# Gated cross-attention and routed experts on one core: row scatters of a batch in four steps ahead of the step's scatter-add, attention woven one step sooner, table counts in two steps, warm-up products removed

## The diff under test

The 16 row scatters of batches 1 and 2 are issued in four steps of four, where they had six steps of two or three; those of batch 1 begin in step 0 and not 1. In each step GpSimd issues them ahead of the scatter-add of that step and behind the copy of the row ids (`index`), where they stood behind both. `AT` and `CNT` fall by one, so attention, routing and counting of batches 2 and 3 stand one step sooner. The counting on VectorE is cut into two parts in consecutive steps, with the turn of the table and the copies of it one step later relative to the count; padding moves accordingly. The 20 products of ones, 512 columns wide, ahead of TensorE's first work are dropped.

```diff
-    AT = {2: 2, 3: 17}
-    CNT = {1: 1, 2: 15, 3: 30}
+    AT = {2: 1, 3: 16}
+    CNT = {1: 0, 2: 14, 3: 29}
@@ GpSimd, in the loop over steps s
-                scatter(s)
                 if s + 2 < S:
                     index(s + 2)
-                share(1, s - 1, 6)
-                share(2, s - AT[2] - 15, 6)
+                share(1, s, 4)
+                share(2, s - AT[2] - 15, 4)
                 share(3, s - AT[3] - 15, 4)
-                if CNT[3] + 6 <= s < CNT[3] + 6 + E:
-                    scatter_pads(2 * (s - CNT[3] - 6))
-                    scatter_pads(2 * (s - CNT[3] - 6) + 1)
+                scatter(s)
+                if CNT[3] + 8 <= s < CNT[3] + 8 + E:
+                    scatter_pads(2 * (s - CNT[3] - 8))
+                    scatter_pads(2 * (s - CNT[3] - 8) + 1)
@@ VectorE: segments, counts and partials are cut in two
-            def segments(r, old, new):
+            def segments_1(old, new):
...
                 seg_step(v.tensor_tensor(total[:], total[:], seg_e[:, E - 1:E], ALU.add))
+
+            def segments_2():
                 seg_wait()
...
@@ VectorE, attention_end(s)
                     if s == CNT[r]:
-                        counts(r)
+                        counts_1(r)
                     if s == CNT[r] + 1:
+                        counts_2()
+                    if s == CNT[r] + 2:
                         tables(r)
-                if s == CNT[3] + 2:
-                    partials()
                 if s == CNT[3] + 3:
+                    partials_1()
+                if s == CNT[3] + 4:
+                    partials_2()
+                if s == CNT[3] + 5:
                     tables(B)
-                if s == CNT[3] + 4:
+                if s == CNT[3] + 6:
                     pads()
-                if s == CNT[3] + 5:
+                if s == CNT[3] + 7:
                     pads_place()
@@ TensorE, its start
-            for _ in range(20):
-                t.matmul(bank[3], ones16[:], ones16[:].rearrange("p (a n) -> p a n", a=1).to_broadcast([P, 4, P]),
-                         start=True, stop=True)
@@ TensorE, attention_end(s)
-                    if s == CNT[r] + 1:
+                    if s == CNT[r] + 2:
                         turn_table(r)
-                if s == CNT[3] + 3:
+                if s == CNT[3] + 5:
                     turn_table(B)
-                if s == CNT[3] + 5:
+                if s == CNT[3] + 7:
                     rank_pads()
```

More of the change, by code:

```diff
@@ L1027, in segments, with counts_1 @@
                 seg_wait()
-            def counts(r):
+            def counts_1(r):
                 dve.wait_ge(s_cnt, r + 1)
@@ L1040, in counts, with counts_2, partials_1 @@
                     dve.wait_ge(s_rowT, r)
-                segments(r, seg_f[(r + 1) % 2], seg_f[r % 2])
+                segments_1(seg_f[(r + 1) % 2], seg_f[r % 2])
+            def counts_2():
+                segments_2()
                 v.scalar_tensor_tensor(slot_row[:], slot[:], float(P), slot_off[:], ALU.mult, ALU.add).then_inc(s_row, 1)
-            def partials():
+            def partials_1():
                 r = B
@@ L1053, in partials, with partials_2 @@
                 seg_wait()
-                segments(r, seg_f[(r + 1) % 2], seg_f[r % 2])
+                segments_1(seg_f[(r + 1) % 2], seg_f[r % 2])
+            def partials_2():
+                segments_2()
                 seg_step(v.tensor_scalar(seg_x[:], seg_r[:, 0:1], -1.0, float(E * N), ALU.mult, ALU.add))
@@ L1289, in _ @@
                 if k == 7:
-                    counts(0)
+                    counts_1(0)
+                    counts_2()
                 if k == 10:
```

## What the kernel has to compute

```python
def attn(m1, m2):                       # m1: 4 x 1024 x 256, m2: 4 x 77 x 192
    q = layernorm(m1) @ Wq + bq; k = layernorm(m2) @ Wk + bk; v = layernorm(m2) @ Wv + bv
    return softmax(q @ k.T * 256 ** -0.5) @ v @ Wo + bo
def ffn(x):
    gate = softmax(x @ gate_w + gate_b)             # 8 experts
    vals, idx = top_k(gate, 2)
    out_e = relu(x @ w1[e] + b1[e]) @ w2[e] + b2[e] # 256 -> 1024 -> 256
    return sum(vals * out_e[idx])
x = x + tanh(g_xattn) * attn(_layernorm(x), ctx)
x = x + tanh(g_ffn) * ffn(_layernorm(x))
```

## Baseline

| | |
|---|---|
| median of 3 runs | 642.08 us (642.07 to 643.12) |
| profiled execution, its own time | 642.87 us |
| its span in the trace | 641.1 us |
| PE busy | 513.5 us, 80% |
| ACT busy | 418.9 us, 65% |
| DVE busy | 406.8 us, 63% |
| POOL busy | 250.8 us, 39% |

### Profiler output for the unedited kernel

How to read it: one execution, slowest core, us unless ns; L and a number is a source line. 1 busy time by engine, 2 the same in 40 slices (tenths; PEclk the granted TensorE clock), 3 DMA queues, 4 the chain that set the end, 5 groups by cost and what they waited for, 6 DMA issues and landing times. The chain is left out here.

```text
span 641.1 us, 15633 instructions
## 1 busy us (share of the span) xinstructions
PE 513.5 (80%) x4717; PEld 431.9 (67%) x4718; DVE 406.8 (63%) x1173; ACT 418.9 (65%) x1061; POOL 250.8 (39%) x270
## 2 busy tenths in 40 slices
PE   6978416524988399888885998889999999999991
PEld 3547205313876388777774887678899999999991
DVE  3248798677785166788661668786566566666650
ACT  1567775455766266666562675668788888888880
POOL 3100227711266222423761232368887333333331
PEclk9585555555999699998996999899999999999997
DMA  6719512914232222424422224144433333333321
GB/s 177 254 35 379 177 66 84 315 66 154 54 95 68 70 34 35 108 42 94 103 60 69 34 38 115 19 92 105 100 64 53 52 53 51 52 53 48 47 27 17
DMA packets 47633, 57.07 MB, mean 89 GB/s; under 512 B 6855, under 2 KB 43197, under 8 KB 47423
## 3 DMA queue, kind: packets, MB, share of 16 engines
q1 hardware_dynamic: 32223, 36.60, 18.9%
q0 software_dynamic: 14064, 18.55, 16.9%
q10 hardware_dynamic: 1264, 0.93, 0.5%
HBM read 33.19 MB, written 24.49 MB: 90 GB/s over the span
## 5 line engine op out<-in xcount | busy, mean ns | idle before, releaser
L640 POOL DMA_INDIRECT out_dram<-pool,idx x71 | 115.1, 1621 | 257.7 <-DVE pool L1386 192.2
L845 ACT ACTIVATE pool<-hid,b1s 128x128 f32<-128x128 f32 x568 | 169.6, 372 | 12.3 <-PE hid L1691 6.2
L1687 PE MATMUL hid<-pool,w1h 128*128 128x256 f16 x568 | 158.5, 279 | 11.3 <-DVE pool L1371 5.2
L1691 PE MATMUL hid<-pool,w1h 128*128 128x256 f16 x568 | 158.5, 279 | 0.0
L1709 PE MATMUL bank<-w2h,pool 128*128 x568 | 154.8, 273 | 1.8 <-issue 1.3
L1711 PE MATMUL bank<-w2h,pool 128*128 x568 | 154.8, 273 | 0.0
L1710 PE MATMUL bank<-w2l,pool 128*128 x568 | 154.8, 273 | 0.0
L1371 DVE TENSOR_TENSOR pool<-hid,pool 128x512 f32<-128x512 f32 x142 | 96.5, 689 | 78.9 <-ACT pool L845 78.9
L1690 PE MATMUL hid<-pool,w1l 128*128 128x128 f16 x568 | 126.8, 223 | 0.0
L1688 PE MATMUL hid<-pool,w1l 128*128 128x128 f16 x568 | 126.8, 223 | 0.0
L854 ACT ACTIVATE pool<-pool 128x512 f16<-128x512 f32 x142 | 89.7, 636 | 44.3 <-DVE pool L1371 44.3
(11 more groups left out here) (254 smaller groups left out, 708.6 us busy)
## 6 DMA issues: line engine op xcount, KB each, us to landing
pool<-in_L_ffn_w_dram SPq DMA_DIRECT2D x12, 1024.0 KB, 11.6
pool<-xs SPq DMA_DIRECT2D x71, 132.5 KB, 2.2
xb<-in_x_dram SPq DMA_DIRECT2D x4, 1024.0 KB, 6.6
out_dram<-xb SPq DMA_DIRECT2D x4, 1024.0 KB, 4.8
out_dram<-pool,idx POOLq DMA_INDIRECT x71
w1h<-in_L_ffn_w_dram SPq DMA_DIRECT2D x1, 1024.0 KB, 6.4
w1l<-in_L_ffn_w_dram SPq DMA_DIRECT2D x1, 1024.0 KB, 9.0
w2h<-in_L_ffn_w_dram SPq DMA_DIRECT2D x1, 1024.0 KB, 11.0
```

Source lines behind the costliest of these rows:

```text
L640: g.indirect_dma_start(out=out_rows, out_offset=bass.IndirectOffsetOnAxis(ap=idx[s % U][:, 0:1], axis=0), in_=y2[s % 3], in_offset=None, c ...
L845: a.activation(hb[:, c * P:(c + 1) * P], bank[c // 2][:, (2 * (c % 2) + 1) * P:2 * (c % 2 + 1) * P], ACT.Identity, bias=b1s[:, ds(e * NH + ...
L1687: t.matmul(o, wh, xhl, start=True, stop=False)
L1691: mm = t.matmul(o, wh, xhl, start=False, stop=True)
```

## Measured

Change in run time: -3.8%.

The changed kernel takes 619.34 us (median of 10 runs, 617.87 to 620.75) where the kernel before takes 644.36 us beside it (10 runs, 642.07 to 645.81): a ratio of 0.9617, 95% interval 0.960 to 0.9634, which is 24.7 us faster (the medians lie 25.0 us apart). The traces differ by 23.3 us (641.1 and 617.8 us).

What follows compares the result with a forecast made beforehand. TensorE was taken to bound the expert steps except where it stands still; 21.0 + 1.0 + 3.2 + 1.5 = 26.7 us, of which 25 expected, gave 617 us, range 612 to 625, with 0.96 for faster.

Steps and rivals of the forecast that it cites:

- The stops as the main term: TensorE's waits for the first tiles with rows of batches 1 and 2: all 21.0 us removed.
- 1.0 us more for batch 3: TensorE's wait for batch 3's rows: 1.0 us removed, as batch 3 gains a step.
- batch 1 in by 195 us: GpSimd's row scatters of batch 1 done near 195 us, some 10 us ahead of TensorE's need at 207.9 us.
- The clock behind the stops: TensorE's work after both stops, granted at 0.50 and 0.66, would run at full clock: 3.2 us less.
- Counting in two parts: Halving the counting shortens TensorE's 1.8 us wait for the table: 1.5 us over the two woven rounds.
- 1.7 us of small waits: Denser expert steps should show small waits of their own, so 25 us expected of the 26.7 us sum.
- a small risk: GpSimd holding back scatter-adds and ids, plus half-clock start without warm-up, outweighs the stops: 646 us; chance of slower 0.03.
- the scatter-add's delay: Later scatter-adds on GpSimd should cost nothing, with three output buffers.
- The dropped products: Dropping the warm-up products ahead of TensorE's first work: given zero.

Runs made afterwards that it cites:

- the pace alone: Kernel before with row scatters of batches 1 and 2 in four steps, batch 1 from step 0, still behind the scatter-add: 629.22 us, ratio 0.978.
- The order alone: Kernel before with each step's scatter-add moved behind its row scatters, six steps kept, batch 1 from step 1: 629.42 us, ratio 0.9781.
- the weave alone: Kernel before with attention and routing of batches 2 and 3 one step sooner and counting in two parts, row scatters and warm-up products kept: 633.88 us, ratio 0.9862.

## Review

### Why the prediction was right

**Main cause.** The kernel is 24.7 us faster because TensorE no longer stops twice, for 10.7 and 10.6 us, ahead of the first tiles that hold rows of batches 1 and 2. Those rows are scattered by GpSimd into the table in four steps and not six (the pace, below), and from an earlier step on, so the last row scatter of batch 1 starts at 193.1 and not 212.9 us, while TensorE turns the tile at 209.7 us, and came to it at 207.9 us before. TensorE's waits for tiles fell from 31.9 to 9.8 us, and what is left is the first load of all. With the pace alone the first stop is gone; with the pace alone and a small power moved out of the way (below) the kernel is 20.4 us faster than before.

**The stops as the main term.** The prediction read them from the trace as 21.0 us, with 1.0 us more for batch 3, and counted all of it. The traces show some 22 us gone. It put four row scatters and a scatter-add at 7.5 us and so batch 1 in by 195 us; the last scatter ends at 194.1 us. The sooner start and the four steps were not run apart; by the timeline each brought half of the 19.8 us.

**The clock behind the stops.** It was put at 3.2 us from the stretches granted at 0.50 and 0.66. The two steps behind the stops became 1.3 and 1.4 us shorter, 2.7 us together; the granted clock there is 1.00 now. Two other stretches at 0.50, some 3.4 us each, stayed: behind the counting for batches 2 and 3, near 290 and 410 us before, 275 and 391 us after. The Trainium skill's page "TensorE: Matmul & The Clock Gate" (What's actually happening) says that the throttled state is the default and that activity releases it; in the expert steps the trace agrees: the clock fell in or behind TensorE's stops and waits (10.7 and 10.6 us, and 1.9 and 1.8 us each with 0.8 us more, before; 2.4 us, and 0.6 with 0.8 us, after) and came back to 1.00 while it worked. A wait says by itself nothing certain: behind one of 1.9 us at 381.7 us it did not fall.

**Counting in two parts.** It was put at 1.5 us, from TensorE's wait of 1.8 us for the table. This term isn't shown, and in batch 2's round it wasn't met. TensorE's waits for the table fell from 4.7 and 0.4 us to 1.7 us, so by 3.4 us; but its waits for VectorE's sum of the hidden layer, which VectorE makes after the counting of the step, rose by as much, from 5.2 to 8.6 us. Around the counting of batch 2 TensorE waited 1.90 and 0.84 us before and 2.44 us now, around that of batch 3 1.84 and 0.84 us before and 1.94, 0.64 and 0.84 us now. The prediction read one waiter behind VectorE and not the second. The cut counting and the weave (attention of batches 2 and 3 among the expert steps) one step sooner, without the rest, gave 9 us (ratio 0.9862), most of it by shrinking the second stop to 4.3 us; the two weren't run apart.

**What was given back.** Taken from one turn of a tile to the next, each of the two stops with the step behind it became 12.15 us shorter, 24.3 us together, and the traces differ by 23.3 us. The rest nearly cancels. The steps ahead of the first stop became 1.9 us longer, where one more step of attention now falls, and those between the stops 1.2 us longer; the fourteen behind the second became 1.1 us shorter, and so did the steps from tile 40 on, where the stop of 1.0 us was. So the whole change outside the two stops and the steps behind them cost 1.0 us in sum, where the prediction had 1.0 and 1.5 us on one side and 1.7 us of small waits on the other. Of these small waits the ones for VectorE's sum are told above; those at the start of the second layer grew from 1.3 to 3.7 us and were not followed further.

**The place ahead of the scatter-add.** Here the prediction was blind. It took the order for a small risk, and expected the scatter-add's delay to cost nothing, which held: VectorE's waits for an output buffer are 4.6 us before and 3.0 us now, none over 0.4 us. It did not ask what else is in GpSimd's queue. With everything else of the change kept and only the scatter-add put back in front, TensorE waits for no tile in the steps around the former stops and the kernel is yet 5 to 6 us slower (624.2 us, ratio 0.9708 against 0.9617): the small power that starts the attention of a woven batch stands behind four row scatters that themselves wait for the step's output, and VectorE waits 9.9 us for it where it waits 2.9 us in the changed kernel. With the pace alone it is 13.3 us, one step takes 15.1 and not 8.9 us, and only 14 us are gained. Moving that power a step sooner in the same kernel brought some 6 us back (629.2 to 623.6 us), which shows the cause. The Trainium skill's page "PSUM — Partial Sum Buffer" (Engine vs sequencer instructions) says that GpSimd's queue is strictly first in, first out; the timeline of the kernel with the pace alone agrees, the power starting 0.04 us after the fourth scatter ends.

That the forecast held in spite of this is in part luck: its sum would have been the same without the new order, and the kernel is then 5 to 6 us slower.

**Which part ended which stop.** The parts overlap: alone, the pace gave 14 us, the order 14 us, and the weave with the counting 9 us, some 37 us where all together give 24.7. The first stop ends with the pace alone. The order alone leaves 9.5 us of both stops, the weave alone 14.9 us. The pace alone with the power out of the way leaves 3.7 us of the second stop. The weave a step sooner on top of the pace ends that too: with the scatter-add still in front batch 2 was in 13.3 us before TensorE turned its first tile, where 5.1 us passed with the stop.

**The dropped products.** Put at zero. With the 20 warm-up products at TensorE's start back the ratio is 0.9605 and without them 0.9617, within each other's interval.

**The size.** 617 us was reckoned from 642.08 us, the median of three runs; beside the changed kernel the same kernel before took 644.36 us. The forecast gain of 25 us met a measured one of 24.7 us, though its terms came to 26.7 us, and the 1.5 us among them for the counting isn't shown.

### What to carry to other kernels

Before work is packed more densely on an in-order engine, list everything else in its queue and who waits for it: here a power of 1.7 us behind four scatters, twice in the run, cost 5 to 6 us in all, more than its own length. The same holds for a piece of work that is cut in two because one engine waits for its end: another wait may stand behind the first half, as the sum of the hidden layer did here. Parts of a change that each shorten the same wait don't add up, and a wait that is taken away may uncover the one behind it, so an experiment's gain is to be read from the step where it should arrive, not from the total alone.

### What the runs showed of the hardware

The granted clock at the start of a trace can't be taken at its word. From 20 to 36 us 35 products of the weights' preparation take all 16.00 us with and without the warm-up products, and each two with 308 columns take 1.39 us in both; yet the clock is shown as 0.50 in the kernel with them and as 1.00 in the changed kernel, which has no product ahead of 10.6 us. TensorE alone, changed kernel:

```profile
0.00:12.00 12.00, 1.38 (x7) 1.00 0.56 125
12.00:20.00 8.00, 6.27 (x27) 1.00 1.01 357
20.00:36.00 16.00, 16.00 (x35) 1.00 0.46 160
```

The changed kernel with the products back:

```profile
12.00:20.00 8.00, 5.63 (x24) 0.60 1.01 357
20.00:36.00 16.00, 16.00 (x35) 0.50 0.46 159
```

TensorE's own products in the changed kernel, both under a shown clock of 1.00:

```profile
31.76 4.34 PE L1479 MATMUL bank<-w2l,w2h 128*128 128x308 f32 x8
...
37.61 1.28 PE L1499 MATMUL bank<-KQ,ones 128*128 128x308 f32 x4 [0.35 <-DVE nrm L920]
```

From its start to that of the next group the first takes 0.52 us a product and the second 0.28 us. By these durations TensorE ran at its lower level (1.2 GHz) from 20 to 36 us in both kernels, though one row shows 1.00; that the row stands at 1.00 until the first change is recorded is our reading of it. The mean clocks of the two kernels over the whole span (0.867 and 0.902) are for that reason not to be compared.
